# Keeping the normalised tokens in DRAM between two stages, and one normalisation moved from VectorE to ScalarE

**Profiler page.** One profiled execution on the slowest core, in us unless ns is written; L12 is line 12 of the kernel. 1 busy time (PEld: TensorE's weight loads), 2 busy tenths in 40 slices (PEclk: granted clock), 3 DMA queues, 4 the chain that ended last, 5 costly groups with the idle time before them and its releaser, 6 DMA issues. The chain is left out here.

```text
span 3184.9 us, 78032 instructions
## 1 busy us (share of the span) xinstructions
PE 2801.6 (88%) x17591; PEld 2312.9 (73%) x17591; DVE 2652.3 (83%) x7714; ACT 2346.1 (74%) x5479; POOL 1974.4 (62%) x4474
## 2 busy tenths in 40 slices
PE   6999999999997599999998888888888888888835
PEld 4777777777775599999997676676767667676713
DVE  5899999999996477777776999999999999999952
ACT  5999999999996355555556888887888888888720
POOL 4777777777774000000004888888888888888860
PEclk8999999999998799999999999999999999999957
DMA  3888887777777899999988665555555556555436
GB/s 88 238 237 237 237 233 231 231 230 230 231 231 198 337 358 359 359 359 362 361 316 279 191 174 166 169 172 165 174 165 171 170 167 174 163 172 169 139 117 235
DMA packets 861519, 716.01 MB, mean 225 GB/s; under 512 B 19910, under 2 KB 807884, under 8 KB 849164
## 3 DMA queue, kind: packets, MB, share of 16 engines
q1 hardware_dynamic: 809740, 639.20, 65.0%
q10 hardware_dynamic: 51200, 75.51, 6.3%
q0 software_dynamic: 512, 0.53, 0.1%
HBM read 412.49 MB, written 302.25 MB: 224 GB/s over the span
## 5 line engine op out<-in xcount | busy, mean ns | idle before, releaser
L410 DVE SCALAR_TENSOR_TENSOR stage<-ps_w,mask_T,gates 128x256 f32 (+1 forms) x1152 | 496.0, 479 | 96.6 <-ACT gates L517 94.9
L587 ACT ACTIVATE hi<-raw 128x1152 fp32r (+1 forms) x256 | 304.7, 1241 | 287.4 <-PE ps_p L655 237.6
L479 PE MATMUL ps_w<-w_hi,xT_hi 128*128 128x512 f32 x1152 | 506.6, 440 | 3.0 <-DVE xT_lo L397 0.6
L619 DVE TENSOR_TENSOR lo<-raw,hi 128x1152 fp32r<-128x1152 f32 x256 | 336.3, 1355 | 202.1 <-ACT hi L587 147.5
L875 ACT ACTIVATE xn<-x,x_shift,x_scale 128x128 f32<-128x128 f32 x1152 | 482.4, 490 | 13.1 <-DMA x<-in_x_dram 13.1
L302 POOL TENSOR_TENSOR small<-small,minus_half 128x12 f32<-128x12 f32 x196 | 452.4, 2308 | 28.1 <-issue 0.4
L481 PE MATMUL ps_w<-w_hi,xT_lo 128*128 128x512 f32 x1152 | 455.3, 395 | 0.0
L480 PE MATMUL ps_w<-w_lo,xT_hi 128*128 128x512 f32 x1152 | 455.2, 395 | 0.0
L651 PE MATMUL ps_p<-hi 128*128 128x384 f32 x1152 | 391.7, 340 | 64.0 <-DVE lo L619 60.8
L517 ACT ACTIVATE gates<-ps_w 128x256 f32<-128x256 f32 x1152 | 392.7, 376 | 61.3 <-PE ps_w L481 56.5
L502 ACT ACTIVATE xn<-xin,small 128x128 f32<-128x128 f32 x960 | 410.9, 487 | 30.0 <-POOL small L444 19.9
(11 more groups left out here) (177 smaller groups left out, 6448.7 us busy)
## 6 DMA issues: line engine op xcount, KB each, us to landing
sides_scratch<-stage SPq DMA_DIRECT2D x144, 1024.0 KB, 6.7
raw<-sides_scratch SPq DMA_DIRECT2D x96, 1536.0 KB, 8.4
xin<-in_x_dram SPq DMA_DIRECT2D x192, 384.0 KB, 6.9
product_scratch<-prod ACTq DMA_DIRECT2D x128, 576.0 KB, 8.4
prodT<-product_scratch SPq DMA_DIRECT2D x192, 384.0 KB, 4.2
x<-in_x_dram SPq DMA_DIRECT2D x192, 384.0 KB, 4.8
out_dram<-x SPq DMA_DIRECT2D x192, 384.0 KB, 3.2
w_a<-in_L_ffn_weight_dram SPq DMA_DIRECT2D x8, 2048.0 KB, 13.2
```

Source lines behind the costliest of these rows:

```text
L410: dve.scalar_tensor_tensor(stage[:, bass.ds(buf, 1), t, :, :, ii // 2, :, ii % 2].rearrange("p b s g c -> p (b s g) c"), ps_w[tile][:, 0:2 ...
L479: pe.matmul(dst[:], hi[:, at], w_hi[:], start=True, stop=False)
```

**Old kernel.**

- median of three runs: 3192.24 us (3188.02 to 3192.92)
- profiled execution: 3186.64 us, span 3184.9 us
- PE busy: 2801.6 us (88%)
- DVE busy: 2652.3 us (83%)
- ACT busy: 2346.1 us (74%)
- POOL busy: 1974.4 us (62%)
- DMA moved: 716.01 MB, mean 225 GB/s

**Reference program.**

```python
h = layernorm(layernorm_1e-6(x)) * ln_g + ln_b          # both over the channels
left  = mask * (h @ Wl + bl) * sigmoid(h @ Wgl + bgl)
right = mask * (h @ Wr + br) * sigmoid(h @ Wgr + bgr)
out = einsum('bikc,bjkc->bijc', left, right)
x1 = x + (layernorm(out) * cg + cb) @ Wo_plus_bias * sigmoid(h @ Wg + bg)
t = layernorm(x1)                                        # tokens
p = softmax(t @ gate_w.T + gate_b, over all tokens); 8 best tokens of each of 64 experts
y = x1 + t-normalisation + scatter of the experts' outputs on those tokens
```

**Modification.** The projections keep the normalised tokens in 16 row slots instead of eight, and store each pair of rows to a DRAM scratch `xn_d` when the pair has been transposed. GpSimd no longer copies scale and shift to `x_scale` and `x_shift`, which are gone. In the finishing stage ScalarE's `normalise` is gone; the sync engine loads the tokens of a pair from `xn_d` five steps ahead, into four buffers instead of two. The normalisation of the first row of x1 moves from VectorE, where it was one operation on 128x384, to ScalarE, three operations on 128x128. GpSimd waits for it one pair back before it overwrites the scales.

```diff
+    xn_d = nc.dram_tensor("normal_scratch", [HALF, P, 2, T, C], F32).ap()
...
-        x_scale = sb("x_scale", [P, N, T])
-        x_shift = sb("x_shift", [P, N, T])
...
-        xn = sb("xn", [P, U // 2, T, C])
+        xn = sb("xn", [P, U, T, C])
...
+            def keep_normal(pair, j):
+
+                sp.wait_ge(xT_done, pair * 2 + 2)
+                sp.dma_start(xn_d[bass.ds(pair, 1)].rearrange("n p r t c -> p (n r t c)"),
+                             xn[:, 2 * j:2 * j + 2].rearrange("p r t c -> p (r t c)")).then_inc(xn_kept[j], 16)
...
                     if j < 2 * T and (not isinstance(b, int) or b > 0):
                         store(b - 1, 1 - buf, j)
+                    if j > 0 or not isinstance(b, int) or b > 0:
+                        keep_normal(b * PAIRS + j - 1, (j - 1) % PAIRS)
...
-                after(pool, xT_done, row.number(2 - U // 2))
+                after(pool, xT_done, row.number(2 - U))
+                after(pool, xn_kept[k // 2], row.q * 16)
...
-                pool.tensor_copy(x_scale[:, bass.ds(row.number(), 2), :], s[:, 3].rearrange("p (r t) -> p r t", t=T))
-                pool.tensor_copy(x_shift[:, bass.ds(row.number(), 2), :], s[:, 5].rearrange("p (r t) -> p r t", t=T))
...
-                after(act, xT_done, row.number(1 - U // 2))
+                after(act, xT_done, row.number(1 - U))
+                after(act, xn_kept[k // 2], row.q * 16)
...
-        xn = sb("xn3", [P, 2, 2, T, C])
+        xn = sb("xn3", [P, XN, 2, T, C])
...
+            def load_normal(pair):
+
+                after(sp, xT_done, pair.number(2 - 2 * XN, 2))
+                sp.dma_start(xn[:, pair.k % XN].rearrange("p h t c -> p (h t c)"),
+                             xn_d[bass.ds(pair.number(), 1)].rearrange("n p h t c -> p (n h t c)")
+                             ).then_inc(xn_in[pair.k % XN], 16)
...
+                after(pool, x1n_done, (pair - NORM1).number())
                 half_scale(pool, st[:, pair.k % 2].rearrange("p a h t s -> p (a h t) s"), small[:, pair.k % 4],
                            minus_half, scales_done)
...
-                pe.wait_ge(xn_done, pair.number(h + 1, 2))
+                pe.wait_ge(xn_in[pair.k % XN], pair.group(XN, 1) * 16)
...
-            def normalise(pair, h):
-
-                if h == 0:
-                    act.wait_ge(loaded[pair.k], pair.group(U, 1) * 32)
-                after(act, xT_done, pair.number(h - 3, 2))
-                row = pair.number(h, 2)
-                for t in range(T):
-                    last = act.activation(xn[:, pair.k % 2, h, t, :], xin[:, pair.k, h, t * C:(t + 1) * C],
-                                          ACT.Identity, bias=x_shift[:, bass.ds(row, 1), t],
-                                          scale=x_scale[:, bass.ds(row, 1), t])
-                last.then_inc(xn_done, 1)
-
...
+            def x1_normalise(pair):
+                act.wait_ge(scales_done, pair.number(1 + RECORD + TURN))
+                after(act, x1T_done, pair.number(-3, 2))
+                s = small[:, (pair.k + RECORD) % 4]
+                for t in range(T):
+                    at = 2 * T + t
+                    last = act.activation(x1n[:, pair.k % 2, 0, t, :], x1[:, pair.k, 0, t * C:(t + 1) * C], ACT.Copy,
+                                          scale=s[:, 3, at:at + 1])
+                last.then_inc(x1n_done, 1)
...
-            def x1_normalise(pair):
-                dve.wait_ge(scales_done, pair.number(1 + RECORD + TURN))
-                after(dve, x1T_done, pair.number(-3, 2))
-                over_std(dve, pair, 0).then_inc(x1n_done, 1)
...
-                if (pair - NORM1).exists():
-                    x1_normalise(pair - NORM1)
```

More of the change, by code:

```diff
@@ L126, in mk_metaformer @@
                     gate_w, gate_b)
-            project(nc, tensors, x_rows, sides_d, ident, w_hi, w_lo, mask_T, x_scale, x_shift)
+            project(nc, tensors, x_rows, sides_d, xn_d, ident, w_hi, w_lo, mask_T)
         multiply(nc, tensors, sides_d, prod_d)
@@ L133, in mk_metaformer @@
         w1_a = sb("w1_a", [P, GR // 2, EG, H])
-        finish_rows(nc, tensors, x_rows, out_rows, prod_d, ident, wg_c, wo_c, bo_bc, gate_wT, gate_b2,
-                    x_scale, x_shift, cand_v, cand_i, exp_sum, w1_a, weight1)
-        experts(nc, tensors, out_tokens, ident, x_scale, x_shift, cand_v, cand_i, exp_sum, w1_a, weight1,
+        finish_rows(nc, tensors, x_rows, out_rows, prod_d, xn_d, ident, wg_c, wo_c, bo_bc, gate_wT, gate_b2,
+                    cand_v, cand_i, exp_sum, w1_a, weight1)
+        experts(nc, tensors, out_tokens, ident, cand_v, cand_i, exp_sum, w1_a, weight1,
                 weight2)
@@ L303, in half_scale, with project @@
     pool.drain()
-def project(nc, tensors, x_rows, sides_d, ident, w_hi, w_lo, mask_T, x_scale, x_shift):
+def project(nc, tensors, x_rows, sides_d, xn_d, ident, w_hi, w_lo, mask_T):
     U = IB
@@ L328, in project @@
         xn_done = sem("p1_xn")
+        xn_kept = [sem(f"p1_xn_kept{n}") for n in range(U // 2)]
         xn_pool = sem("p1_xn_pool")
@@ L373, in _ @@
                 block_of_rows(b, b % 2)
+            keep_normal(N // 2 - 1, PAIRS - 1)
             for piece in range(2 * T):
                 store(NB - 1, (NB - 1) % 2, piece)
+            for j in range(PAIRS):
+                sp.wait_ge(xn_kept[j], 16 * NB)
             for buf in range(2):
@@ L446, in scales @@
                 at = 2 * T - 1
-                pool.tensor_scalar(xn[:, (k + 1) % (U // 2), T - 1, :], xin[:, k + 1, (T - 1) * C:T * C],
+                pool.tensor_scalar(xn[:, k + 1, T - 1, :], xin[:, k + 1, (T - 1) * C:T * C],
                                    s[:, 3, at:at + 1], s[:, 5, at:at + 1], ALU.mult, ALU.add).then_inc(xn_pool, 1)
-                pool.tensor_copy(x_scale[:, bass.ds(row.number(), 2), :], s[:, 3].rearrange("p (r t) -> p r t", t=T))
-                pool.tensor_copy(x_shift[:, bass.ds(row.number(), 2), :], s[:, 5].rearrange("p (r t) -> p r t", t=T))
             def step(row):
@@ L466, in transposes @@
                 for t in range(T):
-                    last = pe.transpose(ps_x[k % 2][:, t * P:(t + 1) * P], xn[:, k % (U // 2), t, :], ident[:])
+                    last = pe.transpose(ps_x[k % 2][:, t * P:(t + 1) * P], xn[:, k, t, :], ident[:])
                 last.then_inc(xT_done, 1)
@@ L501, in normalise @@
                     at = k % 2 * T + t
-                    last = act.activation(xn[:, k % (U // 2), t, :], xin[:, k, t * C:(t + 1) * C], ACT.Identity,
+                    last = act.activation(xn[:, k, t, :], xin[:, k, t * C:(t + 1) * C], ACT.Identity,
                                           bias=s[:, 5, at:at + 1], scale=s[:, 3, at:at + 1])
@@ L659, in _, with finish_rows @@
             steps(pe, step, C, BODY, 0, first=2)
-def finish_rows(nc, tensors, x_rows, out_rows, prod_d, ident, wg_c, wo_c, bo_bc, gate_wT, gate_b2,
-                x_scale, x_shift, cand_v, cand_i, exp_sum, w1_a, weight1):
+def finish_rows(nc, tensors, x_rows, out_rows, prod_d, xn_d, ident, wg_c, wo_c, bo_bc, gate_wT, gate_b2,
+                cand_v, cand_i, exp_sum, w1_a, weight1):
     U = 2 * GROUP
-    LOAD, NORM, TURN, WEIGH = 6, 3, 2, 1
+    LOAD, TURN, WEIGH = 6, 2, 1
     ADD, RECORD, NORM1, TURN1, LOGITS, SEARCH, PLACES, EXPS = 1, 2, 4, 5, 6, 7, 8, 8
+    XN, LOAD_XN = 4, 5
     x_pairs = x_rows.rearrange("(n h) p t c -> n p h t c", h=2)
@@ L703, in finish_rows @@
         w1_in = sem("p3_w1")
-        xn_done = sem("p3_xn")
+        xn_in = [sem(f"p3_xn_in{n}") for n in range(XN)]
         scales_done = sem("p3_scales")
@@ L754, in store @@
                              x1[:, k].rearrange("p h (t c) -> p (h t) c", t=T)).then_inc(stored[k], 16)
+            def load_normal(pair):
[3 more added lines that the diff above has]
+                             ).then_inc(xn_in[pair.k % XN], 16)
             def step(pair):
+                if (pair + LOAD_XN).exists():
+                    load_normal(pair + LOAD_XN)
                 if (pair + LOAD).exists():
@@ L807, in tokens @@
             def tokens(pair, h):
-                pe.wait_ge(xn_done, pair.number(h + 1, 2))
+                pe.wait_ge(xn_in[pair.k % XN], pair.group(XN, 1) * 16)
                 after(pe, xcp_done, pair.number(h, 2))
                 for t in range(T):
-                    last = pe.transpose(ps_x[:, t * P:(t + 1) * P], xn[:, pair.k % 2, h, t, :], ident[:])
+                    last = pe.transpose(ps_x[:, t * P:(t + 1) * P], xn[:, pair.k % XN, h, t, :], ident[:])
                 last.then_inc(xT_done, 1)
@@ L915, in step @@
                 for h in range(2):
-                    for stage, at in ((gate, weigh), (tokens, turn), (normalise, pair + NORM), (tokens1, back)):
+                    for stage, at in ((gate, weigh), (tokens, turn), (tokens1, back)):
                         if at.exists():
                             stage(at, h)
+                    if h == 0 and (pair - NORM1).exists():
```

(9 more changed lines are left out.)

**Effect.** The kernel now needs 1.4% less time.

The changed kernel takes 3146.29 us (median of four runs, 3141.93 to 3150.42) against 3192.05 us for the kernel before. The ratio is 0.9859, 95% interval 0.9842 to 0.9876.

The account below looks back on a forecast made before the run. The prediction took GpSimd to bound the finishing stage and TensorE the projections. From 3192 us it took 30 us for ended collisions and added 8 us for the stores: 3170 us, range 3152 to 3218 us.

Parts of the forecast that it names:

- 30 us gained in the finishing stage: Finishing stage: 0.155 us less a step over 192 steps once the x1 normalisation leaves VectorE, 30 us less.
- 8 us lost to the stores: Projections: 192 added stores of 384 KB, 75.5 MB, bring the DMA share to about 1.0; mostly hidden, 8 us lost.
- the projections are bound by TensorE: Projections: TensorE, busy 199.46 of 200 us, sets the limit; no gain was counted there.
- The feared case: Projections become bound by DMA at 290 GB/s for 302 MB: 1,041 instead of 995 us, 46 us more; kernel 3208 us.
- the loads in the finishing stage fit: Finishing stage: the added loads of the tokens fit; no time was put on them.
- The mechanism in the finishing stage: Finishing stage: GpSimd sets the pace; without VectorE's normalisation its short product loses 0.125 us less a step, its power 0.03 us.

**Why the prediction was wrong.**

**The main cause.** The forecast of 3170 us was made of 30 us gained in the finishing stage, 8 us lost to the stores, and nothing for GpSimd's two copies. The change gained 46 us because it shortened GpSimd's chain of operations in both stages where GpSimd sets the pace, not because the tokens are loaded instead of computed. Taking GpSimd's two small copies out of the unchanged kernel gave 20.9 us (3170.35 against 3191.23 us); moving the normalisation of the first row of x1 from VectorE to ScalarE in the unchanged kernel gave 25.7 us (3165.54 us). Putting the copies back into the changed kernel brought it from 3146.29 to 3171.19 us, moving the normalisation back to VectorE to 3170.37 us. Loading the tokens instead of computing them, which is all that is left of the change, gained nothing in either of two pairs of kernels that differ by it: 3171.19 against 3165.54 us, and 3170.37 against 3170.35 us.

**The step that failed: "the projections are bound by TensorE".** The forecast took this from TensorE being busy 199.46 of 200 us, so it gave nothing for the two copies that GpSimd lost there, where 20.9 us were to be had, and only a cost for the stores. But the records of matmuls overlap (starts 0.23 us apart, 0.40 us each): with the copies gone TensorE did 2.0% more matmuls in the same stretch (967 instead of 948 in 200 us). The stage went at GpSimd's pace. GpSimd was shown as busy for only 462 of 600 us, yet it had no pause at the start of a pair of rows (1.1 us of idle time over 118 pairs); the rest of its time lay in gaps between short operations, of 0.06 to 0.19 us each in the mean. Without the copies it pauses there for 19.6 us over 121 pairs, so something else sets the pace, and the pair goes from 5.08 to 4.97 us. Two copies of 0.19 us each filled about 0.28 us of the chain (the next pair's first operation starts 0.28 us after the first copy), and only 0.11 us of that was gained before the next limit. Which one is next, TensorE or VectorE, was not tried.

A page of the Trainium skill warns of the first misreading: "Perfetto Trace Analysis", section "Identifying the Most-Contended Engine", says that the busy time of matmuls is no good measure of how near TensorE is to its roofline, because they are pipelined. This case's trace agrees: 99.7% busy, with 2.0% of room. For VectorE, ScalarE and GpSimd the same section finds the bottleneck by busy time. Here VectorE was busy 544 and ScalarE 551 of 600 us, and GpSimd with 462 us (77%) was the limit; the measurement decides.

**The cost of the stores was a term of 8 us, and in the projections it measured near nothing.** The forecast read the DMA engines' share of 0.81 as a fraction of a ceiling and expected the stores to bring it to 1.0 and some waiting with it. The share went to 1.04 and the traffic from 235 to 316 GB/s, and the projections ran at the same pace with the stores as in the unchanged kernel without copies (2898 and 2897 matmuls in 600 us). With the copies in place it was 2832 with the stores and 2839 without, 0.2% less. The feared case, projections limited to 290 GB/s, is refuted by those 316 GB/s. Where the finishing stage begins does not settle the rest: it is a few microseconds later with the stores (1678.3 against 1676.4 us without copies, 1703.8 against 1698.7 us with them), but two profiles with the same code up to there differ by 4.4 us (1678.3 and 1682.6 us).

**What did cost something was put at nothing: "the loads in the finishing stage fit".** They fit once the stage runs, but not in its first steps. There TensorE waited 8.8 us for loads of the tokens in three waits, and GpSimd, behind it, 4.2 us for VectorE's records. From the start of the stage to GpSimd's tenth power it took 68.8 to 70.1 us in the three kernels that load the tokens and 64.7 to 65.3 us in the three that do not. The loads of the tokens landed there in 8.7 us (median, 1678 to 1748 us) against 3.8 us from 1800 to 2800 us, with the DMA engines at a share of 1.05 and 361 GB/s; what made them slow was not tried.

The same section of the Trainium skill's "Perfetto Trace Analysis" also says that busy time of the 16 DMA engines misleads, and the share of 1.04 without a slowdown agrees. The Trainium skill's "SBUF — State Buffer", section "Summary: rules for kernel authors", gives about 358 GB/s as the figure for transfers to and from device memory. The trace agrees roughly: the product stage moved 361 GB/s, and 316 GB/s in the projections were below it. It is no ceiling here: from 1020 to 1040 us the changed kernel moved 423 GB/s.

**The mechanism in the finishing stage was right, and nearly its size.** The forecast said that GpSimd sets the pace, that ScalarE's lost work frees nothing, and that the gain is the end of collisions between VectorE's normalisation and GpSimd's short operations: 0.155 us a step, 30 us. The step went from 6.98 to 6.83 us, 0.149 us or 28.7 us over 192 steps; the stage got 24.9 us shorter (1375.1 to 1350.3 us), because the waits for the loads took some 4 us back. The product that collides went from a mean of 335 to 212 ns and the power from 2310 to 2278 ns, together the 0.155 us. With the operation back on VectorE the product took 334 ns and the stage 1380.5 us, although ScalarE was busy only 513 of 1,000 us; with it on ScalarE and ScalarE's other normalisation kept, ScalarE was busy 927 us and the stage took 1347.5 us, as short as in the whole change (1350.3 us). No run took the 0.55 us of that operation off VectorE and kept the collisions. That they, and not VectorE's own relief, are the gain rests on the traces: in either kernel GpSimd waits for no engine in this stage's steady part, and its step got shorter by what its two operations got shorter.

That the two engines meet at all has a rule in the Trainium skill, "SBUF — State Buffer", section "Who interferes with whom": a VectorE instruction with two inputs in SBUF contends with a GpSimd instruction that reads SBUF, and the order of issue decides which of them is held up. The trace agrees that they contend: the product of 0.21 us took 0.67 us beside VectorE's multiplication of x1 by the broadcast scales. On the order it does not plainly agree. By the profile's starts that product began 0.05 us before the multiplication (2215.44 and 2215.49 us) and was still the one held up; and the multiplication that began at 2230.46 us, during a power (2230.08 us, 2.28 us long), took its usual 0.54 us, and the power was not longer either.

**What to carry to other kernels.**

Look for the engine that never waits at the start of its round, not for the one with the highest busy share: here overlapping records made TensorE look full, and gaps between short operations made GpSimd look idle. When two engines are near the limit, count every small operation that a change takes off the one that never waits, in every stage, even if the change is about something else. Try a move of work alone before adding the traffic that came with it: here storing and loading the tokens gained nothing in either comparison (0.0 and 5.7 us longer), and the two small changes made alone add up to the whole gain (46.6 us), though no run made just these two together.

**What the runs showed that was not expected.**

The DMA share of the profile is no fraction of a ceiling here: it stood at 1.04 over 600 us of the projections, at 317 GB/s, while the product stage moved 361 GB/s at 0.96. A share above 1 says nothing about waiting by itself: at 1.04 the projections lost nothing, and at 1.05 the first steps of the finishing stage waited for their loads. And the loads of x in the projections landed sooner with more traffic, in 4.9 us (median) instead of 6.9 us, while the stores of the sides took 7.1 instead of 6.7 us; why was not tried.
